# VectorE's program in an attention and mixture kernel: the residual add of the attention output ahead of the low part of the second norm

### Which function is being tuned?

```python
# x: 64 x 64 x 256, ctx: 64 x 64 x 64, all float32
def xattn(q, k, v, Wc, bc):            # 16 heads of 16, 4 groups of keys and values
    scores = jnp.einsum('bghsd,bgtd->bghst', qh, kh) * scale
    probs = jax.nn.softmax(scores, axis=-1)
    out = jnp.einsum('bghst,bgtd->bghsd', probs, vh)
    return out @ Wc.T + bc
def ffn(x):
    probs = softmax(x @ gate_weight.T)              # 32 experts
    top_val, top_idx = jax.lax.top_k(probs, 8)      # normalized to sum 1
    w_tg = ...                                      # summed into 8 groups
    h = jnp.einsum('th,goh->tgo', x, gate_up_proj[dominant_experts])
    act = silu(gate) * up
    return jnp.einsum('tg,tgh->th', w_tg, jnp.einsum('tgi,ghi->tgh', act, dn))
x = x + xattn(layernorm(x), ctx, ctx, Wc, bc)
x = x + ffn(layernorm(x))
```

### What was edited?

In the step of VectorE's program two blocks change places. The residual add of pair o (X plus SB[0], releasing `x1_ready`) now stands directly behind the low part of the first norm, and the low part of the second norm of pair m (releasing `x2_lo`) stands behind it. The waits and the operations in each block are the same, and no other engine's program is changed.

```diff
                 if ln is not None:
                     xs_part_lo(ln)
+                if o is not None:
+                    dve.wait_ge(wc_done, o + 1)
+                    dve.wait_ge(xb_ready, o + 1)
+                    dve.tensor_tensor(pair(X, o), pair(X, o), SB[0][:, 0:D], ALU.add).then_inc(x1_ready, 1)
                 if m is not None:
                     dve.wait_ge(x2_hi, m + 1)
                     dve.tensor_tensor(X2_lo[:, :, :].rearrange("p k t -> p (k t)"), T[2][:, 0:D],
                                       X2_hi[:, :, :].rearrange("p k t -> p (k t)").bitcast(F32), ALU.subtract).then_inc(x2_lo, 1)
-                if o is not None:
-                    dve.wait_ge(wc_done, o + 1)
-                    dve.wait_ge(xb_ready, o + 1)
-                    dve.tensor_tensor(pair(X, o), pair(X, o), SB[0][:, 0:D], ALU.add).then_inc(x1_ready, 1)
                 if d is not None:
                     dve.wait_ge(down_done, d + 1)
                     dve.tensor_tensor(pair(X, d), pair(X, d), SB[1][:, 0:D], ALU.add).then_inc(final, 1)
```

### What did one profiled run look like?

One profiled execution on the slowest core, in us unless ns is written; L12 is line 12 of the kernel. 1 busy time (PEld: TensorE's weight loads), 2 busy tenths in 40 slices (PEclk: granted clock), 3 DMA queues, 4 the chain that ended last, 5 costly groups with the idle time before them and its releaser, 6 DMA issues.

```text
span 451.8 us, 11088 instructions
## 1 busy us (share of the span) xinstructions
PE 420.0 (93%) x3122; PEld 406.6 (90%) x3122; DVE 341.2 (76%) x1179; ACT 293.4 (65%) x850; POOL 198.8 (44%) x299
## 2 busy tenths in 40 slices
PE   0697889999999999999999999999999999999995
PEld 0597889999999999999999999999999999999995
DVE  3768787777887777778877777788777877786762
ACT  2668776777667667676677676766776667654441
POOL 3311255444545454445454544454445444434533
PEclk9859899999999999999999999999999999999998
DMA  5799300000000000000000000000000000000000
GB/s 120 181 215 326 61 2 12 13 0 12 12 12 12 12 12 12 0 12 12 12 12 12 12 12 1 11 12 12 12 12 12 12 8 4 13 12 13 23 13 24
DMA packets 27457, 14.52 MB, mean 32 GB/s; under 512 B 17554, under 2 KB 27442, under 8 KB 27442
## 3 DMA queue, kind: packets, MB, share of 16 engines
q1 hardware_dynamic: 27298, 14.21, 12.6%
q10 hardware_dynamic: 144, 0.13, 0.2%
HBM read 10.14 MB, written 4.19 MB: 32 GB/s over the span
## 4 chain that ended last, share of the span: by engine, by line
PE 67%; issue 10%; ACT 10%; DVE 5%; SPq 3%; DMA 1%; POOL 1%; ACTq 1%; DVEq 1%; POOLq 0%
PE PV L371 11%; PE U L385 8%; PE U L387 8%; PE U L386 8%; PE SB L353 8%; PE T L396 5%; PE T L361 4%; ACT VB L536 3%; PE SB L403 3%; PE SB L404 3%; PE SB L405 3%; ACT KT L550 3%; DVE X L801 2%; PE T L336 2%; ACT X_hi L623 2%
## 5 line engine op out<-in xcount | busy, mean ns | idle before, releaser
L856 POOL TENSOR_TENSOR GW<-GT,WG 128x384 f32<-128x384 f32 x64 | 53.0, 828 | 111.2 <-DVE WG L781 70.8
L385 PE MATMUL U<-WU_hi,X_hi 128*128 128x384 f32 (+1 forms) x256 | 94.7, 370 | 0.0
L387 PE MATMUL U<-WU_hi,X_lo 128*128 128x384 f32 (+1 forms) x256 | 87.3, 341 | 0.0
L386 PE MATMUL U<-WU_lo,X_hi 128*128 128x384 f32 (+1 forms) x256 | 87.0, 340 | 0.0
L828 POOL TENSOR_TENSOR rs<-ag,half 128x1 f32<-128x1 f32 x64 | 35.3, 551 | 113.8 <-DVE ag L646 113.8
L860 POOL TENSOR_TENSOR AW<-AU,GW 128x384 f32<-128x384 f32 x64 | 64.5, 1008 | 17.0 <-DVE AU L680 13.2
L564 ACT ACTIVATE GT<-U 128x192 f32<-128x192 f32 x128 | 42.0, 328 | 42.4 <-PE U L387 42.4
L371 PEld LDWEIGHTS PV<-VB,PT 128*128 128x128 f32 x512 | 65.7, 196 | 0.0
L371 PE MATMUL PV<-VB,PT 128*128 128x34 f32 x512 | 64.3, 271 | 0.0
L556 ACT ACTIVATE PR<-SM 128x512 f32<-128x512 f32 x64 | 40.6, 636 | 29.6 <-DVE SM L672 29.5
L570 ACT ACTIVATE AT_hi<-T 128x384 fp32r<-128x384 f32 x64 | 32.3, 505 | 40.2 <-PE T L396 40.2
(11 more groups left out here) (85 smaller groups left out, 996.8 us busy)
## 6 DMA issues: line engine op xcount, KB each, us to landing
out<-X SPq DMA_DIRECT2D x32, 128.0 KB, 1.7
X<-in_x SPq DMA_DIRECT2D x1, 3328.0 KB, 18.3
V<-in_ctx SPq DMA_DIRECT2D x2, 896.0 KB, 9.8
GU_raw<-in_L_ffn_gate_up_proj SPq DMA_DIRECT2D x8, 192.0 KB, 3.9
CTX<-in_ctx SPq DMA_DIRECT2D x1, 832.0 KB, 17.0
DN_raw<-in_L_ffn_down_proj SPq DMA_DIRECT2D x8, 96.0 KB, 4.0
X<-in_x SPq DMA_DIRECT2D x1, 512.0 KB, 5.9
WC_raw<-in_L_xattn_Wc SPq DMA_DIRECT2D x4, 64.0 KB, 4.3
```

The lines of the kernel that those rows point to most:

```text
L385: pe.matmul(o, X2_hi[:, k, :], WU_hi[:, k, cols], start=(k == 0), stop=False)
L386: pe.matmul(o, X2_hi[:, k, :], WU_lo[:, k, cols], start=False, stop=False)
L387: m = pe.matmul(o, X2_lo[:, k, :], WU_hi[:, k, cols], start=False, stop=(k == KC - 1))
L856: pool.tensor_tensor(GW[:, cols].rearrange("p (g i) -> p g i", i=I), GT[:, cols].rearrange("p (g i) -> p g i", i=I), WG[:, n * h:(n + 1) * ...
```

### How long did it take before?

| what | value |
|---|---|
| time, median of 3 runs | 454.81 us (453.27 to 456.13) |
| span of the profiled execution, its own time | 451.8 us |
| granted TensorE clock, mean over the span | 0.977 |
| granted TensorE clock, 87 to 383 us (the loop) | 1.00 |
| TensorE matmuls busy | 420.0 us (93%) |
| VectorE busy | 341.2 us (76%) |
| ScalarE busy | 293.4 us (65%) |
| GpSimd busy | 198.8 us (44%) |
| chain that ended last, by engine | PE 67%, issue 10%, ACT 10%, DVE 5% |

### Faster or slower?

Run time went down by 3.1%.

The changed kernel takes 440.31 us (median of 4 runs, 440.24 to 441.17); beside it the kernel before took 454.22 us (453.27 to 456.13). The ratio is 0.969, with a 95% interval of 0.967 to 0.972: 3.1% faster, 13.9 us by the medians. The profiled executions span 439.4 us after and 451.8 us before, 12.4 us apart. A run's time is 1.7 to 1.8 us above its span, so these two are a run of about 453.6 us, one of the shorter ones of before, and one of 441.2 us, the longest of after. The other 1.5 us of the medians' difference is spread between executions of one kernel and can't be placed in a trace.

The account below looks back on a forecast made before the run. The prediction took TensorE to set the steady loop's time, with one recurring break before the scores until VectorE's residual add ended. Gaining 0.3 to 0.5 us in about 25 steps, 454.8 less 10.5 gave 444.3 us, range 441.5 to 449.5.

Parts of the forecast that it names:

- the subtraction loses nothing: VectorE's low part of the second norm: still begins at 241.60 us, when ScalarE's copy is there, though the add precedes it.
- the operand it yields has slack in the loop: Low part of the scores' operand, from VectorE's subtraction: needed over 1 us later, so it should not bind.
- the copy and the transposes ahead of it move forward with TensorE: ScalarE's chain, starting at the transposes of K: claimed to move forward with TensorE; no separate size given.
- the size of the term: TensorE's stop before the scores: 0.3 to 0.5 us gained in about 25 steps, 8 to 12 us.
- some of it perhaps already hidden: Reservation on the scores' first load starting at 241.91 and not 242.41 us: part of the 0.5 us a step.
- just late enough: Scores' second half, waiting for the down projection's add (ending near 242.35 us), comes some 0.5 us behind the first.
- the 0.4 that would have undone the gain: Strongest way to no gain: scores' second half or the probabilities become the new stop, take 0.4 us back, leaving 454 us.

### Why the forecast of about 10.5 us was right in its mechanism and wrong in its size

**The cause.** In the kernel before, TensorE stopped once a step ahead of the first matmuls of the scores, 12.2 us in 24 cases on the weight loads, until VectorE's residual add had cleared the PSUM bank. The add's data had been there for over 1 us; it stood in VectorE's queue behind a subtraction (the low part of the second norm) that waited for a late copy of ScalarE. Moved ahead of the subtraction, it fills that idle time, TensorE's stop goes, and a step of the loop falls from 12.876 to 12.410 us: 10.7 us in 23 steps, of 12.4 us between the two profiled executions and 13.9 us between the medians, 454.22 and 440.31 us. Two runs show that it is this stop and not the order itself. With the new order kept and TensorE made to wait for the next add of VectorE instead, the step was 12.873 us again and the kernel took 452.18 us, against 454.26 for the kernel before beside it. With VectorE's old order kept and ScalarE's late copy moved 0.65 us of work forward, the kernel took 438.73 us, at 12.338 us a step.

VectorE works in its program's order here: in the kernel before, the add, its data ready at 240.64 us, began at 241.95, behind the subtraction at 241.60, and where the subtraction needed no waiting the same order cost nothing: with ScalarE's copy earlier, the scores' first weight load had no idle time ahead of it. The Trainium skill states this order in PSUM — Partial Sum Buffer, section Engine vs sequencer instructions: the queues of ScalarE, VectorE and GpSimd are "strict FIFO", first in, first out. The traces agree.

**What held.** The forecast that the subtraction loses nothing held: it begins as before when ScalarE's copy is there (idle 0.21 us ahead of it, not 0.52). That the operand it yields has slack in the loop held too: with the subtraction one place further back still, behind the add of the down projection too, a step took 12.333 us. That the copy and the transposes ahead of it move forward with TensorE also held, else the gain would not have repeated in each step.

**What failed: the size of the term.** The forecast saw a stop of 0.5 us but took 0.3 to 0.5 us a step as the gain, 0.42 in the middle, in about 25 steps, since "some of it perhaps already hidden". Nothing was hidden. Without any stop a step took 12.333 us, 0.543 less than before; 0.077 of that came back in the changed kernel as a small new wait, told below, and 0.466 us a step were gained. The idle time ahead of the scores' weight loads, 0.51 us, was the better measure. The matmuls' idle time, 0.27 us in such a step, is too small: in the trace their ends are modelled, and one shown as 0.28 us long starts 0.12 us before the next. Their 8.3 us in 25 cases, or 0.33 us each, is no better, as one case of 1.7 us at the start, which the change did not touch, is in it. A stop of only 0.17 us, put into the changed kernel, made it 444.29 us, so TensorE had no slack to hide one in.

What lies outside the 23 steps between the loop's first and last scores was undercounted as well: 1.7 us were gained there, where the forecast had two steps, or less than 1 us. A stop as long stood once more behind the loop in the kernel before (0.53 us, with no releaser named), and 1.15 us were gained up to the first weight load of the loop's scores.

The traces' own sum is 12.4 us, 1.9 more than the forecast's 10.5. That alone would have forecast 442.4 us from 454.8, inside the range of 441.5 to 449.5. The measured 440.31 us lies 2.1 us lower. Of these, 0.6 are the median of before, which came out at 454.22 and not 454.81 us with one more run, and 1.5 are the part of the medians' difference that the two profiled executions don't show. They fit the spread of the kernel before (452.41 to 455.88 us in 13 runs, against 440.24 to 441.17 in 4 of the changed one); what makes its executions vary is open. The range ended too near, since it left no room for the full 0.5 us together with that spread.

**A step that was off by little.** The second half of the scores was to find the down projection's add "just late enough", with a wait there as the way in which the gain could be lost. It does wait, but 0.07 us and not the 0.4 that would have undone the gain: with that add one place earlier the eight matmuls of the scores take 0.95 us and not 1.02, and the step 12.333 us. That kernel still took 440.43 us, since the subtraction, now last, held up the up projection in the unrolled steps at the end: the stretch from the last scores to the end took 56.8 us and not 55.0.

### What carries over to other kernels?

On an engine that works in program order, look for an operation whose data are long there, which the bottleneck engine waits for, and which stands behind another that waits itself: either put it ahead, or make the late operand come earlier. Here the one gave 13.9 us and the other 15.5. Where the bottleneck engine is busy without a break otherwise, take the whole idle time ahead of its weight loads, times all steps that have it, the unrolled ones too, as the gain, and then ask what the next wait gives back: here 0.077 of 0.543 us. Check the pipeline's drain apart from the loop: an order that is best in the steady step can cost as much at the end, where less work covers a late operand.

### What did the runs show that was not expected?

- A stop of TensorE counts in full, down to hundredths of a microsecond. With stops of 0.51 and 0.17 us ahead of the scores' weight loads, put in by one wait of TensorE that was moved and one that was added, the step was 12.873 and 12.542 us; with the rest of 0.07 us it was 12.410, and without any 12.333. Each is 0.01 to 0.04 us more than the stop that the trace shows.
- The rest of 0.07 us stood in no row of the waits. It showed only as 1.02 us where the chain elsewhere has 0.95 for the same eight matmuls.
- The kernel before varies by 3.5 us from run to run (13 runs), the changed one by 0.9 us (4 runs). No trace here says why, and the mean granted clock does not order the runs: 452.41 us had 0.980, 455.85 had 0.974 and 455.88 had 0.989.
